# A wavelet tokeniser at the head of a vision kernel: image quarters, one gate chain, half strips and one load queue

### What does this kernel compute?

```python
for _ in range(3):
    cur, h, v, d = _dwt2(cur)
    details.append((h, v, d))
aw = jax.nn.sigmoid(cur.reshape(B, -1) @ Wa + ba)
rec = cur * aw[:, :, None]
for (h, v, d), (Wd, bd) in zip(reversed(details), [(Wd1, bd1), (Wd2, bd2), (Wd3, bd3)]):
    flat = jnp.stack([h, v, d], axis=1).reshape(B, -1)
    w = jax.nn.softmax(flat @ Wd + bd, axis=-1)
    rec = _idwt2(rec, h * w[:, 0, None, None], v * w[:, 1, None, None], d * w[:, 2, None, None])
# then: class token in front, layernorm, linear attention and MLP, layernorm, top-2 of 8 experts
```

### What was edited?

Everything but the last item is in the tokeniser; the arithmetic is the same.

- *Loads:* all on SyncE's queue: quarters 0 and 1, the weights of the finest bands, quarters 2 and 3, the other weights, the ten small loads, then the raw weights. The two larger weight matrices are laid over 96 partitions, not 48, so 19 weight transposes do what 34 did. GpSimd's projections wait for the last quarter.
- *Analysis:* both steps of level 1 run quarter by quarter. The constant reductions follow the analysis, and two small steps for the token ids join them.
- *Dot products:* a unit of finest bands is now three blocks, one of each band, from one quarter; TensorE weaves weights, bands and products in the order of the quarters.
- *Gates:* one selection, one sum, one exponential and one division for all levels, after the last product.
- *Last inverse level:* ScalarE scales the diagonal band; VectorE makes rows 0 to 7 of each strip, signals, then rows 8 to 15.
- *Relayout:* token tile j takes half a strip (8 rows) from each of 16 partitions. Partition 8 s + r of tile j holds row 16 s + 8 j + r. SyncE issues all 16: three tiles after the first half, three after the second, then the rest. GpSimd issues none.
- *Ids and stores* follow the new order of the tokens: `store_h1` is two DMAs, one for each tile.

Blocks and relayout, shared by the engines:

```diff
+        det_units = [(1, detT[1][:, 3 * P * j:3 * P * (j + 1)],
+                      [det[1][:, 1024 * c + P * j:1024 * c + P * (j + 1)] for c in range(3)]) for j in range(8)]
...
         def relay(eng, b, j, done):
-            p0 = STRIPS * b + STRIPS // T * j
-            eng.dma_start(h[:, T * b + j, :], img[p0:p0 + STRIPS // T, :].rearrange("p (r n) -> p r n", r=ROWS)
+            p0, c0 = STRIPS * b, RUN * IMG * j
+            eng.dma_start(h[:, T * b + j, :], img[p0:p0 + STRIPS, c0:c0 + RUN * IMG].rearrange("p (r n) -> p r n", r=RUN)
                           ).then_inc(done, 16)
```

SyncE:

```diff
-            for i in range(PIECES):
+            load_piece(0)
+            load_piece(1)
+            sp.dma_start(wd[1][0:2 * BANDS, :], t["L0_tok_Wd3"].rearrange("(q n) k -> q (n k)", q=2 * BANDS)
+                         ).then_inc(wd3_loaded, 16)
+            load_piece(2)
+            load_piece(3)
...
+            for dst, src in smalls:
+                sp.dma_start(dst, src).then_inc(smalls_loaded, 16)
...
-            sp.wait_ge(image_ready, 1)
-            for b in range(B):
-                relay(sp, b, 0, relaid[min(b, 4)])
-                if b >= HELPED:
-                    relay(sp, b, 1, relaid[min(b, 4)])
+            for j in range(T):
+                sp.wait_ge(image_ready, j + 1)
+                for b in range(3):
+                    relay(sp, b, j, relaid[b])
+            for b in range(3, B):
+                for j in range(T):
+                    relay(sp, b, j, relaid[min(b, 4)])
...
             def store_h1(g, par):
                 sp.wait_ge(h1_ready, g + 1)
-                sp.dma_start(sums[bass.ds(g * SEQ + 1, IMG), :].rearrange("(t p) n -> p t n", p=P),
-                             h[:, bass.ds(T * g, T), :]).then_inc(stored[par], 16)
+                for j in range(T):
+                    sp.dma_start(sums[bass.ds(g * SEQ + 1, IMG), :].rearrange("(s t r) n -> s t r n", s=STRIPS, t=T)[:, j, :, :],
+                                 h[:, bass.ds(T * g + j, 1), :].rearrange("p o n -> p (o n)")).then_inc(stored[par], 16)
```

GpSimd:

```diff
+            pool.wait_ge(img_loaded[PIECES - 1], 16)
             for hh in range(HEADS):
...
-            for b in range(HELPED):
-                relay(pool, b, 1, helped[b])
```

VectorE:

```diff
+            for i in range(PIECES):
+                dve.wait_ge(img_loaded[i], 16)
+                analyse(1, img, IMG, ROWS, i, PIECES)
+            dve.wait_ge(bands_ready, 4 * PIECES)
+            analyse(2, app[1], IMG // 2, ROWS // 2, 0, 1)
+            dve.wait_ge(bands_ready, 4 * (PIECES + 1))
+            analyse(3, app[2], IMG // 4, ROWS // 4, 0, 1)
...
+            dve.wait_ge(dots_ps, 2)
+            for i in range(2):
+                ins = dve.tensor_tensor(dotted[:, i, :, :], psDots[i].rearrange("p (b s) -> p b s", s=STRIPS),
+                                        own.rearrange("p (o s) -> p o s", o=1).to_broadcast([P, B, STRIPS]), ALU.mult)
...
+            dve.wait_ge(scaled, 1)
+            for part in range(2):
+                r0, m0 = 4 * part, 1024 * part
+                for r, g in ((0, gate[:, 8:9]), (1, gsc[:, 14:15])):
+                    ins = dve.scalar_tensor_tensor(out=rows4[:, r0:r0 + 4, r, :], in0=d0[:, r0:r0 + 4, :], scalar=g,
+                                                   in1=base[:, r0:r0 + 4, :], op0=ALU.mult, op1=ALU.add)
+                for r, op in ((0, ALU.add), (1, ALU.subtract)):
+                    ins = dve.scalar_tensor_tensor(out=diff4[:, r0:r0 + 4, r, :], in0=d1[:, r0:r0 + 4, :],
+                                                   scalar=gate[:, 9:10], in1=d2[:, r0:r0 + 4, :], op0=ALU.mult, op1=op)
+                link(ins)
+                for two, op in ((0, ALU.add), (1, ALU.subtract)):
+                    ins = dve.tensor_tensor(o2[:, m0:m0 + 1024, two], lohi[:, m0:m0 + 1024],
+                                            lohi[:, 2048 + m0:2048 + m0 + 1024], op)
+                ins.then_inc(image_ready, 1)
...
-            dve.wait_ge(relaid[0], 16)
-            dve.wait_ge(helped[0], 16)
+            dve.wait_ge(relaid[0], 16 * T)
```

ScalarE:

```diff
+            act.wait_ge(gates_ready, 1)
+            diagonal = det[1][:, 2048:3072]
+            act.activation(diagonal, diagonal, ACT.Identity, scale=gate[:, 10:11]).then_inc(scaled, 1)
```

TensorE:

```diff
+            turn_bands(0)
+            turn_bands(1)
+            pe.wait_ge(wd3_loaded, 16)
+            for u in range(4):
+                turn_weights(u)
+            turn_bands(2)
+            turn_bands(3)
+            pe.wait_ge(wdT_sb, 4)
+            dot_bands(0)
+            dot_bands(1)
...
+            dot_bands(10).then_inc(dots_ps, 1)
```

More of the change, by code:

```diff
@@ L52 @@
 TURNED_FIRST = 4
+RUN = ROWS // T
 BANDS = 3 * STRIPS
@@ L56 @@
 PIECES = 4
-HELPED = 3
 class Chain:
@@ L234, in build @@
         b1now = [cut(small, KH) for _ in range(2)]
-        dots = cut(small, B)
         picked = cut(small, 8)
@@ L342, in build @@
         relaid = [sem(f"relaid{i}") for i in range(5)]
-        helped = [sem(f"helped{i}") for i in range(HELPED)]
         wd_zeroed = sem("wd_zeroed")
@@ L904, in _ @@
                                   ).then_inc(bands_ready, 1)
-                ins = dve.tensor_tensor(band(app[lvl][:, 0:q]), lo4[:, :, 0, :], lo4[:, :, 1, :], ALU.add)
-                ins.then_inc(bands_ready, 1)
-                dve.wait_ge(bands_ready, 4 * lvl)
-                cur, side, rows = app[lvl], side // 2, rows // 2
+                dve.tensor_tensor(band(app[lvl][:, 0:q]), lo4[:, :, 0, :], lo4[:, :, 1, :], ALU.add
+                                  ).then_inc(bands_ready, 1)
+            for i in range(PIECES):
[5 more added lines that the diff above has]
+            analyse(3, app[2], IMG // 4, ROWS // 4, 0, 1)
+            dve.wait_ge(bands_ready, 4 * (PIECES + 2))
+            dve.wait_ge(consts_ready, 1)
+            dve.tensor_reduce(own, ident.rearrange("p (b s) -> p s b", b=B), AX_X, ALU.add)
+            dve.tensor_reduce(picked, ident.rearrange("p (k s) -> p k s", k=8), AX_X, ALU.add)
+            dve.tensor_reduce(band_sum, ident.rearrange("p (g k s) -> p k g s", g=2, k=4), AX_XY, ALU.add)
+            link(dve.tensor_reduce(dots[:, 0:1], eights, AX_X, ALU.add))
+            link(dve.tensor_scalar(ids[:, :, 0], ids[:, :, 0], dots[:, 0:1], None, ALU.add))
             dve.wait_ge(smalls_loaded, 16 * len(smalls))
@@ L926, in logits_of @@
-            def logits_of(i, spans, levels):
-                dve.wait_ge(totals_ready, i + 1)
-                for c0, c1, scale in spans:
-                    ins = dve.scalar_tensor_tensor(out=gate[:, 8 * i + c0:8 * i + c1], in0=psTotal[i][:, c0:c1],
-                                                   scalar=scale, in1=bd[:, 8 * i + c0:8 * i + c1], op0=ALU.mult,
-                                                   op1=ALU.add)
-                link(ins)
-                g3 = gate[:, 8 * i:8 * i + 4 * levels].rearrange("p (l k) -> p l k", k=4)[:, :, 0:3]
-                top3 = gsc[:, 0:levels].rearrange("p (l o) -> p l o", o=1)
-                link(dve.tensor_reduce(gsc[:, 0:levels], g3, AX_X, ALU.max))
-                dve.tensor_tensor(g3, g3, top3.to_broadcast([P, levels, 3]), ALU.subtract).then_inc(logits_ready, 1)
+            dve.wait_ge(dots_ps, 2)
@@ new lines, in _ @@
+            levels = gate[:, 0:12].rearrange("p (l k) -> p l k", k=4)[:, :, 0:3]
+            dve.wait_ge(totals_ready, 1)
+            for i, c0, c1, scale in ((0, 0, 3, 0.25), (0, 4, 8, 0.125), (1, 8, 11, 0.5)):
+                ins = dve.scalar_tensor_tensor(out=gate[:, c0:c1], in0=psTotal[i][:, c0 - 8 * i:c1 - 8 * i],
+                                               scalar=scale, in1=bd[:, c0:c1], op0=ALU.mult, op1=ALU.add)
+            link(ins)
+            link(dve.tensor_reduce(gsc[:, 0:3], levels, AX_X, ALU.max))
@@ L939, in spread @@
+            dve.tensor_tensor(levels, levels, gsc[:, 0:3].rearrange("p (l o) -> p l o", o=1).to_broadcast([P, 3, 3]),
+                              ALU.subtract).then_inc(logits_ready, 1)
             def spread(lvl, c0, ngh):
@@ L1464, in bands_out @@
             def bands_out(s):
-                dst = det_units[turn_order[s]][1]
+                dst = det_units[s][1]
                 act.wait_ge(detT_ps, s + 1)
                 act.copy(dst, psTurn[s % 4][0:dst.shape[0], 0:dst.shape[1]]).then_inc(detT_sb, 1)
-            for s in range(7):
+            for s in range(2):
                 bands_out(s)
+            for u in range(4):
+                weights_out(u)
+            for s in range(2, 6):
+                bands_out(s)
+            for u in range(4, 6):
+                weights_out(u)
@@ L1470, in _ @@
+            for s in range(6, 11):
+                bands_out(s)
+            levels = gate[:, 0:12].rearrange("p (l k) -> p l k", k=4)[:, :, 0:3]
             act.wait_ge(logits_ready, 1)
             act.activation(gate[:, 7:8], gate[:, 7:8], ACT.Exp, scale=-1.0)
-            coarse = gate[:, 0:8].rearrange("p (l k) -> p l k", k=4)[:, :, 0:3]
```

(4 more changed lines are left out.)

231 lines of the change are left out of this document (111 added, 120 removed).

### What does the profiler show before the change?

The page is one execution under the profiler, slowest core; times in us unless marked ns, Lnnn a source line. Parts: engine busy times, 40 slices in busy tenths (PEclk is TensorE's granted clock), DMA queues, the critical chain, the costliest instruction groups (busy, mean ns, idle before and its releaser), DMA issues.

```text
span 731.7 us, 14599 instructions
## 1 busy us (share of the span) xinstructions
PE 683.7 (93%) x4607; PEld 604.6 (83%) x4608; DVE 342.4 (47%) x1029; ACT 295.1 (40%) x762; POOL 290.2 (40%) x324
## 2 busy tenths in 40 slices
PE   0887999999999999999999999999999999999993
PEld 0755889999888877788888789899999999999993
DVE  5584667666532644654566554333333333233320
ACT  0432556666532364444345242334242433333330
POOL 7013666776652443453533333323232322222221
PEclk9978999999959999999999999999999999999997
DMA  8605999900000297011021253221221211122210
GB/s 212 220 3 98 257 290 286 254 2 0 2 0 1 102 378 269 16 45 45 26 79 59 96 176 102 37 44 31 43 36 28 36 32 30 30 36 37 36 22 0
DMA packets 53223, 63.98 MB, mean 87 GB/s; under 512 B 6348, under 2 KB 48768, under 8 KB 53008
## 3 DMA queue, kind: packets, MB, share of 16 engines
q1 hardware_dynamic: 41264, 50.61, 24.1%
q0 software_dynamic: 8112, 9.04, 7.4%
q10 hardware_dynamic: 3808, 3.82, 1.8%
HBM read 31.01 MB, written 31.38 MB: 85 GB/s over the span
## 4 chain that ended last, share of the span: by engine, by line
PE 75%; DVE 7%; DMA 5%; SPq 5%; issue 2%; POOL 2%; ACT 2%; DVEq 0%; POOLq 0%; ACTq 0%
PE bank L1703 71%; SPq L574 3%; DMA arena<-in_L_tok_Wa 2%; PE bank L2210 1%; DMA out_tokens<-dense,slot_ids 1%; DMA out_tokens<-h 1%; DMA h<-arena 1%; SPq L642 1%; DVE small L549 1%; POOL small L570 1%; PE bank L1819 1%; POOL arena L764 1%; SPq L578 1%; DVE dense L562 1%; PE bank L1881 1%
## 5 line engine op out<-in xcount | busy, mean ns | idle before, releaser
L1703 PE MATMUL bank<-arena,dense 128*128 (+2 forms) x1408 | 305.7, 386 | 1.2 <-ACT arena L1497 0.8
L1703 PEld LDWEIGHTS bank<-arena,dense 128*128 128x128 f32 (+1 forms) x1408 | 246.0, 191 | 37.4 <-ACT arena L1596 2.5
L1672 ACT ACTIVATE dense<-bank,small 128x128 f32<-128x128 f32 x320 | 91.3, 370 | 181.3 <-PE bank L1703 181.3
L857 POOL DMA_INDIRECT out_tokens<-dense,slot_ids x40 | 78.0, 1950 | 204.3 <-DVE dense L1415 196.2
L1703 PEld LDWEIGHTS bank<-dense 128*128 128x128 f32 x1280 | 149.1, 192 | 1.9
L1703 PE MATMUL bank<-dense 128*128 128x128 f32 x1280 | 149.5, 275 | 0.0
L1703 PE MATMUL bank<-dense,arena 128*128 128x256 f32 (+2 forms) x688 | 106.7, 354 | 1.1 <-ACT arena L1510 0.7
L764 POOL TENSOR_TENSOR arena<-arena 128x512 f32<-128x512 f32 x64 | 80.3, 1277 | 41.8 <-ACT arena L1530 41.8
L1703 PEld LDWEIGHTS bank<-dense,arena 128*128 128x128 f32 (+2 forms) x688 | 82.8, 188 | 16.9 <-issue 4.5
L1596 ACT ACTIVATE arena<-bank,small 128x256 f32<-128x256 f32 x128 | 53.8, 472 | 81.5 <-PE bank L1703 75.6
L1703 PE MATMUL bank<-arena 128*128 128x34 f32 (+7 forms) x756 | 81.2, 300 | 4.3 <-ACT arena L1596 1.6
(11 more groups left out here) (247 smaller groups left out, 580.6 us busy)
## 6 DMA issues: line engine op xcount, KB each, us to landing
routed_rows<-x SPq DMA_DIRECT2D x8, 2385.0 KB, 25.7
arena<-in_L_ffn_w SPq DMA_DIRECT2D x13, 1024.0 KB
dense<-routed_rows SPq DMA_DIRECT2D x40, 132.5 KB
arena<-in_L_ffn_w ACTq DMA_DIRECT2D x3, 1024.0 KB
arena<-in_x SPq DMA_DIRECT2D x4, 512.0 KB, 7.0
arena<-in_L_attn_w SPq DMA_DIRECT2D x2, 1024.0 KB
out_tokens<-h SPq DMA_DIRECT2D x8, 256.0 KB
h<-arena SPq DMA_DIRECT2D x13, 128.0 KB
```

The source lines that it names most:

```text
L857: pool.indirect_dma_start(out=sums[:, :], out_offset=bass.IndirectOffsetOnAxis(ap=slot_ids[par][:, 0:1], axis=0), in_=y[par], in_offset=No ...
L1672: act.activation(hT[par][:, k, :], psUP[par][c][:, P * m:P * m + P], ACT.Silu, bias=b1now[par][:, k:k + 1]).then_inc(hT_sb, 1)
L1703: return pe.matmul(out, lhsT, rhs, start=start, stop=stop, **kw)
```

### What were the times without the change?

| what | us |
|---|---|
| median of 3 runs | 736.08 |
| lowest and highest | 735.43, 736.83 |
| the profiled execution, its own time | 733.56 |
| its span, first to last instruction | 731.7 |
| TensorE busy | 683.7 (93%) |
| VectorE busy | 342.4 (47%) |
| ScalarE busy | 295.1 (40%) |
| GpSimd busy | 290.2 (40%) |

### What was predicted before the run?

The kernel was taken as a TensorE pipeline behind a start: first tokens from 59.47 to 48.3 us (-11.2), stores +0.5, total -10.7; 736.08 - 10.7 = 725.4 us. Own range 721 to 728, reasoned out to 719 and 731.

### Did it help?

The edit saved 1.6% of the run time.

The changed kernel takes 722.52 us (median) against 735.75: ratio 0.9835, 95% interval 0.9806 to 0.9863. The forecast was 725.4, the range 719 to 731. The profiled execution took 721.75 (span 720.0), 11.8 less than the one of before; the sum gave -10.7.

What follows compares the result with a forecast made beforehand.

Steps and rivals of the forecast that it cites:

- First quarter: Image load: VectorE starts at 4.6 us instead of 5.17, bounds about 4.0 and 5.17.
- Analysis by quarters: VectorE's level 1: four quarters of 2.8 us each, ending at 15.8 instead of 18.6.
- TensorE: Start: slow for some 9 us, then fast; dot products ready at 24.4 instead of 30.66, bounds 23.4 and 29.6.
- One gate chain: From products to the last inverse level: 10.0 us instead of 11.75, bounds 9.8 and 10.4, ending at 34.4.
- Last inverse level: VectorE's last image step: 10.45 us instead of 10.2, half the image at 39.6, all at 44.85.
- Relayout: Image to token tiles: last tile waited for lands 3.5 us after issue instead of 6.84, at 48.3.
- TensorE's cover: TensorE's turning of the other weights ends near 48.1, covered by about 3.5 us before its attention work.
- Stores of h: Storing h in two DMAs: costs 0 to 3 us, 0.5 taken.
- TensorE staying slow to the end of the products: Rival, start: products at 29.6 instead of 24.4, +5.2, so 730.6 us; chance 0.15.
- The slow relayout: Rival: half strips bring no faster relayout, last tile lands 6.84 or more after issue, +3.3, 728.7 us; chance 0.17.
- Late weights: Rival: TensorE's remaining weights land behind the small loads, cover gone and some 3 us more lost, 728; chance 0.05.
- The slower case: Rival: attention runs longer at the slow clock, 24 us more than before, 738 us and more; chance 0.03.

Runs made afterwards that it cites:

- the repeat: The changed kernel as it is, measured once more: 723.23 us against 734.70, ratio 0.9835.
- the lone quarter: The changed kernel, with SyncE waiting until the image's first quarter has landed before it issues any other load: 724.66 us, ratio 0.9869.
- the run with the late bands: The changed kernel with level 1's column steps of all four quarters first, then the row steps that write the bands: 729.62 us, ratio 0.9931.
- the run with split products: The changed kernel with level 2's six products written alternately to columns 0 to 63 and 64 to 127: one execution at 723.6 us.
- the better order: The changed kernel, with TensorE turning the coarsest bands before level 2's products and VectorE making constants while GpSimd takes the class root: 724.70 us, ratio 0.9862.
- the filled wait: The changed kernel with twelve unread TensorE transposes in the wait for the first tokens: 722.66 us, ratio 0.9826.

### Why was the prediction right, and where it was not?

| step (end, us) | predicted | measured |
|---|---|---|
| VectorE starts | 4.6 | 5.13 |
| level 1 done | 15.8 | 15.93 |
| levels 2, 3 done | 19.8 | 19.93 |
| products there | 24.4 | 24.98 |
| last inverse level starts | 34.4 | 34.66 |
| whole image | 44.85 | 44.84 |
| first tokens | 48.3 | 48.06 |
| first attention work | 51.6 | 51.28 |
| shift of the profiled time | -10.7 | -11.8 |

The mechanism was right: the start got shorter, step by step, and the rest moved along. That single landmarks agree to 0.3 us is luck, since the repeat has its first tokens 1.08 later; and the 0.01 at the whole image is three errors that cancel: +0.58 up to the products, -0.32 in the gates, -0.27 in the last inverse level.

- *First quarter: mis-sized.* The term was -0.57, the measured one -0.04. The bound of 4.0 added a small load's 2.1 and the rest at the rate of the whole stage; the lone quarter needs 4.05 from its issue. What the cleared queues are worth lies elsewhere: in ten profiled executions with them (the lone quarter left out) the first quarter was there at 5.03 to 5.19, in three without at 5.17, 6.48 and 6.72. The one trace of before had shown the best of these. And "0, at worst 1.5" for the later quarters holds only with the queues cleared: the third lands by 9.97 (the run with the late bands) and is asked for at 10.47; with the other loads beside it, it comes at 13.21.
- *Analysis by quarters: right.* 2.67 each against 2.8, level 2 at 2.80 (15.93 to 18.73): no operation in it runs some 0.55 longer, as one did before beside GpSimd.
- *TensorE: right in sum, by a wrong reading.* I took the four products at 27.57 for slow clock. In the changed kernel four such products take the same 1.08 at 23.78, behind fast transposes (four in 0.63 at 22.49). I put it down to their place in the same columns; the run with split products shows that for level 2, for this level no run does. The slow part was real, but is seen in the transposes: six take 1.51 at 7.70 and 0.87 at 15.03. That it was the clock is not shown: the granted clock reads 1.00 from 8 to 12 us, as the prediction had noted of the kernel before. And the wait for ScalarE's copy of level 3, which the sum names, is all but missing in its 24.4: 7.0, 9 us of slow work (9/22 of it all) and the rest at the fast rate (13/22 of 14, or 8.3) make 24.3. It took 0.67 (ahead of 23.78), and the products came 0.58 late.
- *One gate chain: right.* 9.68 (24.98 to 34.66), below the 10.0, and below the lower bound by 0.1.
- *Last inverse level: right.* 10.18 (34.66 to 44.84) against 10.45.
- *Relayout: right.* 3.22 against 3.5. The prediction named both causes and did not split them: the shape gives 1.9, the early issue 1.7.
- *TensorE's cover: right, smaller.* 2.17 us of idling instead of 3.5. It was never lost; but it is no reserve that a faster start could use up, since it stayed at 2.17 with the better order too.
- *Stores of h: mis-sized, below the resolution.* The idling is 1.06 against 1.16: 0 instead of +0.5.
- *The rivals.* TensorE staying slow to the end of the products: no, its transposes were slow until about 15 us and then fast. So its 730.6 did not come: bursts with waits between them are fast here too, as the transposes at 22.49 between waits of 0.33 and 0.67 show. The slow relayout: refuted. Late weights: no. The slower case, with its slow stretches in the attention: right mechanism, wrong place and size. They sit in the first three images, not only near 200 us, and both compared kernels have the same two. The prediction had overlooked them in the trace of before:

```profile
84.59 4.76 PE L1703 MATMUL bank<-dense,arena 128*128 128x256 f32 x40
...
102.17 6.20 PE L1703 MATMUL bank<-dense,arena 128*128 128x256 f32 x48
```

In the profile of the changed kernel they cost 3.3 us (48 products at 90.08 take 6.37 instead of 4.72, and 40 at 72.73 take 4.71 instead of 3.08), in the run with the better order 6.8, in that with the filled wait 6.4. That cancels between the two kernels, and need not have: with the better order the start is 0.65 shorter than in the changed kernel's profile and the span 4.4 longer.

The shift exceeds the sum by 1.1: 0.24 at the tokens, 0.5 at the stores, 0.11 since the statistics of before began at 59.58, behind the landing at 59.47, and 0.45 at the first four transposes of the attention (1.11 in the earlier trace rows, 0.66 now), less 0.12 at the sixteen products behind them (5.13 before, 5.25 now). The 0.45 is chance: the repeat has 1.11 again. The median lies 2.9 below the forecast, 1.8 more than that: the profiled execution of before was 2.5 below the median that the forecast starts from, the one after 0.8 below its own.

### What carries over to other kernels?

When work can be cut along its loads, cut both steps of it: the row steps that fill the load waits, together with TensorE's early start, were worth 6.8 us when undone, more than the relayout. For a DMA from SBUF to SBUF count the partitions that it reads, and issue it for the part that is ready; here each of the two gave half. Before believing a gain of 1 or 2 us, check the place where all later landmarks shift by the same amount: here it lies behind the first few images, and a gain of that size ahead of it can be taken back by TensorE's clock. And look at single executions before trusting a median: here those of two versions fall into two groups some 4 us apart.

### What did the hardware show that I had not expected?

- TensorE's clock falls while the profile shows it busy. In the changed kernel its rows leave no gap from 88 to 92 us, and the granted clock is 0.75 over these 4 us: 1.00, which is 2.4 GHz, in the first half and 0.50, which is 1.2 GHz, in the second. Before it fell, TensorE ran 32 products of 34 columns each; but it ran the same 32 at 105.10 as well, and there the clock stayed at 1.00 (105 to 114 us). The Trainium skill, TensorE: Matmul & The Clock Gate, "HAM oscillation — how this bites in real kernels", puts such falls down to waits between bursts. The wait ahead of the first tokens agrees with it (5.25 to 3.69 once filled); in front of these stretches no row shows a wait, so it does not explain them.
- Where these stretches fall, and how many there are, differs between kernels and between executions of one kernel. The profile with the better order has a start 0.65 us earlier than the changed kernel's and 3.5 us more of slow work, but three of its six executions are 3.0 to 4.2 us faster than the other three, so it is not the kernel alone that decides. Behind 165 us every version of the changed kernel keeps its distance to the changed kernel's profile to the end, to 0.8 us. What decides how many stretches there are isn't settled here.
- Products with 64 columns of weights take 0.16 us each in alternate halves of the columns (12 records, that is six products, in 0.94) and 0.25 in the same half (1.50); alternating with products of another height makes levels 2 and 3 together, ten products, take 0.85 us longer (3.39 against 2.54).
